# The last block's output path in two halves of 256 columns, and new orders of calls

### Which function is being tuned?

```python
xn = layernorm(x)                                # 256 channels
z, xBC, dt = split(xn @ W_in)                    # 512, 768, 8
xBC = silu(causal_conv(xBC, conv_w) + conv_b)    # 4 taps
X, B, C = split(xBC)                             # 8 heads of 64, states of 128
y = ssd(X * dt, dt * a, B, C) + X * D            # decay products and states
y = y * silu(z)
y = y * rsqrt(mean(y * y) + eps) * rms_w
h = xn + y @ W_out                               # 512 -> 256
out = x + layernorm(h) * ln_g + ln_b + tanh(xn @ F1 @ F2 @ F3 + bias)
```

### What was edited?

For the last block, `sum_y`, `apply_gate`, `transpose_y`, `y_high`, `y_low` and `out_project` become pairs of calls on 256 columns each. The transposes of the first half go to `zf_bank`, those of the second to `conv0`, in place of `yd_bank`. The six output products of the first half wait for its low part alone. The order of the calls in all four lists is new.

```diff
+        half_bank = (zf_bank, conv0)
...
+            def half_sum_y(i):
+                cols = slice(i * D, (i + 1) * D)
+                dve.wait_ge(yc_in_psum, OB)
+                dve.wait_ge(ty_done, OB)
+                v.tensor_tensor(yd_bank[:, cols], yd_bank[:, cols], t1[:, (OB - 1) % 2, cols], ALU.add).then_inc(half_sum, 1)
+
+            def half_gate_y(i):
+                b, cols = OB - 1, slice(i * D, (i + 1) * D)
+                dve.wait_ge(half_sum, i + 1)
...
+                v.tensor_tensor(yg[:, b % 2, cols], yd_bank[:, cols], gate[:, b, cols], ALU.mult).then_inc(half_gate if i == 0 else yg_done, 1)
+
+            def half_low_y(i):
+                cols = slice(i * D, (i + 1) * D)
+                dve.wait_ge(half_high, i + 1)
+                v.tensor_tensor(ytl[:, (OB - 1) % 2, cols], half_bank[i][:, cols], yts[:, (OB - 1) % 2, cols].bitcast(F32), ALU.subtract)\
+                    .then_inc(half_low if i == 0 else ytl_done, 1)
...
+            def half_high_y(i):
+                b, cols = OB - 1, slice(i * D, (i + 1) * D)
+                act.wait_ge(*((half_t, 1) if i == 0 else (yt_in_psum, OB)))
+                act.wait_ge(o_in_psum, b - 1)
+                s.activation(yts[:, b % 2, cols], half_bank[i][:, cols], ACT.Copy).then_inc(half_high, 1)
...
+            def half_transpose(i):
+
+                pe.wait_ge(*((half_gate, 1) if i == 0 else (yg_done, OB)))
+                take(half_bank[i], ytl_done, OB)
+                for ki in (2 * i, 2 * i + 1):
+                    last = tr(half_bank[i][:, ki * P:(ki + 1) * P], yg[:, (OB - 1) % 2, ki * P:(ki + 1) * P], ident[:, :])
+                last.then_inc(half_t if i == 0 else yt_in_psum, 1)
+
+            def half_out(i):
+                pe.wait_ge(*((half_low, 1) if i == 0 else (ytl_done, OB)))
+                if i == 0:
+                    take(tok0, h_done, OB)
+                for ki in (2 * i, 2 * i + 1):
+                    yh, yl = (t[:, (OB - 1) % 2, ki * P:(ki + 1) * P] for t in (yts, ytl))
+                    mul(tok0[:, 0:D], yh, woh[:, ki], start=ki == 0, stop=False)
+                    mul(tok0[:, 0:D], yh, wol[:, ki], start=False, stop=False)
+                    last = mul(tok0[:, 0:D], yl, woh[:, ki], start=False, stop=ki == KI - 1)
+                if i == 1:
+                    last.then_inc(o_in_psum, 1)
```

The ends of the lists, of GpSimd:

```diff
             last_variance(5)
-            add_input(5)
-            rms_scale(6)
+            last_scale(5)
+            add_input(6)
             rms_scale(7)
-            last_scale(5)
             last_variance(6)
-            add_input(6)
             last_scale(6)
+            last_variance(7)
             add_input(7)
-            last_variance(7)
             last_scale(7)
```

of DVE, ScalarE and TensorE:

```diff
-            sum_y(7)
-            apply_gate(7)
+            half_sum_y(0)
+            half_gate_y(0)
+            half_sum_y(1)
+            half_gate_y(1)
             last_h(6)
+            half_low_y(0)
             last_gain(5)
+            half_low_y(1)
+            output(5)
             last_stats(6)
             last_sums(6)
-            y_low(7)
-            output(5)
             last_gain(6)
             last_h(7)
...
+            half_high_y(0)
+            half_high_y(1)
             square(7)
-            y_high(7)
             branch(7)
...
             y_diag(7)
             out_project(6)
-            transpose_y(7)
+            half_transpose(0)
+            half_transpose(1)
+            half_out(0)
+            half_out(1)
             branch_project(7)
-            out_project(7)
```

And the start of TensorE's list, as one example of the new orders:

```diff
             warm(0)
             warm(1)
+            warm(2)
             transpose_x(0, 0)
             transpose_x(0, 1)
-            warm(2)
             warm(3)
-            dt_project(0)
+            warm(4)
             transpose_x(1, 0)
             transpose_x(1, 1)
-            warm(4)
-            warm(5)
+            dt_project(0)
             conv_project(0, 4)
             conv_project(0, 0)
```

More of the change, by code:

```diff
@@ L758, in _ @@
             valid_dt(2)
+            norm_variance(9)
+            decay_exponents(2)
+            weigh_front(3, 0)
             halo(6)
-            decay_exponents(2)
-            add_bias(8)
+            halo(7)
+            late_rows()
             combine(2)
+            c_low()
+            weigh_front(3, 1)
+            weigh_front(3, 2)
             run_on(2, 5)
-            halo(7)
+            norm_scale(9)
             run_on(2, 4)
             run_on(2, 3)
-            norm_scale(9)
+            halo(8)
             run_on(2, 2)
@@ L1381, in _ @@
+            tap(9, 2, 0)
+            tap(9, 3, 0)
+            tap(9, 3, 1)
             weigh(1, 1)
-            tap(9, 2, 0)
+            last_h(0)
+            tap(9, 3, 2)
+            branch_bias_low()
+            weigh(2, 0)
             tap(9, 2, 1)
-            scale_off(1)
-            last_h(0)
+            sum_y(1)
             tap(9, 2, 2)
-            tap(9, 3, 0)
-            sum_y(1)
             apply_gate(1)
-            weigh(2, 0)
+            x_times_dt(2)
+            new_state(1)
@@ L1391, in _ @@
             dt_relu(5)
-            new_state(1)
-            branch_bias_low()
-            tap(9, 3, 1)
-            x_times_dt(2)
-            tap(9, 3, 2)
+            last_stats(0)
             weigh(2, 1)
             y_low(1)
-            last_stats(0)
+            last_sums(0)
+            softplus_reciprocal(5)
+            tap(10, 4, 0)
+            scale_off(2)
+            tap(10, 4, 1)
+            tap(10, 4, 2)
+            causal(3)
+            new_state(2)
             tap(10, 5, 0)
-            scale_off(2)
@@ L1420, in _ @@
-            y_low(2)
+            apply_gate(2)
             scale_off(3)
             last_sums(1)
+            x_times_dt(3)
+            tap(10, 0, 0)
+            tap(10, 0, 1)
+            new_state(3)
             weigh(3, 1)
+            tap(10, 0, 2)
+            y_low(2)
+            causal(4)
+            tap(10, 1, 0)
             tap(10, 1, 1)
-            tap(10, 0, 0)
+            weigh(4, 0)
+            tap(10, 1, 2)
+            sum_y(3)
+            apply_gate(3)
+            tap(10, 2, 0)
@@ L1443, in _ @@
-            tap(10, 2, 0)
-            y_low(3)
-            low_rows(5)
-            output(1)
-            weigh(5, 0)
-            tap(10, 2, 1)
-            tap(10, 2, 2)
-            new_state(4)
-            tap(10, 3, 0)
-            sum_y(4)
-            last_h(3)
-            apply_gate(4)
+            scale_off(4)
+            causal(5)
+            y_low(3)
+            x_times_dt(4)
+            tap(10, 3, 0)
+            tap(10, 3, 1)
+            tap(10, 3, 2)
+            output(1)
@@ L1455, in _ @@
+            tap(10, 2, 1)
+            last_sums(2)
+            weigh(5, 0)
+            tap(10, 2, 2)
+            low_rows(5)
+            last_h(3)
+            sum_y(4)
+            last_stats(3)
+            apply_gate(4)
+            last_sums(3)
+            new_state(4)
+            last_gain(2)
+            last_gain(3)
             weigh(5, 1)
-            tap(10, 3, 1)
-            last_stats(3)
             x_times_dt(5)
             y_low(4)
-            tap(10, 3, 2)
+            output(2)
@@ L1461, in _ @@
+            scale_off(5)
             causal(6)
-            scale_off(5)
+            last_h(4)
+            last_stats(4)
             weigh(6, 0)
-            output(2)
-            last_h(4)
-            last_sums(3)
             sum_y(5)
+            x_times_dt(6)
+            new_state(5)
             apply_gate(5)
-            new_state(5)
-            last_gain(3)
             weigh(6, 1)
-            x_times_dt(6)
-            last_stats(4)
+            scale_off(6)
+            causal(7)
@@ L1474, in _ @@
             y_low(5)
-            causal(7)
-            scale_off(6)
+            last_sums(4)
+            output(3)
             weigh(7, 0)
             x_times_dt(7)
+            new_state(6)
             sum_y(6)
-            last_sums(4)
             apply_gate(6)
-            new_state(6)
-            output(3)
             weigh(7, 1)
+            last_gain(4)
             y_low(6)
             scale_off(7)
-            last_gain(4)
             last_h(5)
             last_stats(5)
+            last_sums(5)
@@ L1717, in _ @@
             conv_in(1, 4)
+            f_high(0)
+            f_high(1)
+            bt_out(0)
             conv_silu(0, 1)
-            bt_out(0)
             conv_in(1, 0)
-            norm_apply(4)
-            conv_silu(1, 2)
+            sums_out(0)
+            x_copy(0, 0)
             conv_in(1, 1)
-            sums_out(0)
-            conv_in(1, 2)
             high_part(3, 0)
             high_part(3, 1)
+            norm_apply(4)
+            conv_in(1, 2)
+            conv_silu(1, 2)
@@ L1833, in _ @@
             x_copy(6, 1)
+            out_high()
+            high_part(9, 1)
+            sums_out(3)
+            conv_silu(7, 2)
             conv_in(8, 4)
-            sums_out(3)
```

(86 more changed lines are left out.)

702 lines of the change are left out of this document (333 added, 369 removed).

### Where does the old version spend its time?

The page is one execution under the profiler, slowest core; times in us unless marked ns, Lnnn a source line. Parts: engine busy times, 40 slices in busy tenths (PEclk is TensorE's granted clock), DMA queues, the critical chain, the costliest instruction groups (busy, mean ns, idle before and its releaser), DMA issues.

```text
span 223.3 us, 4220 instructions; the slowest of 8 cores (222.4 to 223.3 us)
## 1 busy us (share of the span) xinstructions
PE 201.3 (90%) x1184; PEld 162.6 (73%) x1184; DVE 189.0 (85%) x413; ACT 184.4 (83%) x337; POOL 146.1 (65%) x310
## 2 busy tenths in 40 slices
PE   0559979999999999998999999999999999999980
PEld 0227968768678969757877767798888888888880
DVE  1386999999999998999996657898989999979994
ACT  2367999999999999996959999999998699697430
POOL 7432173946789487721968478735489796998872
PEclk9999999999999999999999999999999999999999
DMA  4997504002021000000000000000000000000002
GB/s 96 240 311 199 106 0 142 4 1 72 0 70 47 4 3 0 0 3 0 0 0 4 0 0 4 0 1 0 3 1 0 26 0 23 1 26 0 26 25 70
DMA packets 8618, 8.45 MB, mean 38 GB/s; under 512 B 658, under 2 KB 8340, under 8 KB 8596
## 3 DMA queue, kind: packets, MB, share of 16 engines
q1 hardware_dynamic: 8452, 8.14, 13.3%
q10 hardware_dynamic: 144, 0.05, 0.1%
HBM read 7.14 MB, written 1.05 MB: 37 GB/s over the span
## 4 chain that ended last, share of the span: by engine, by line
PE 55%; DVE 18%; issue 8%; ACT 7%; POOL 5%; DMA 3%; SPq 1%; POOLq 0%; ACTq 0%; DVEq 0%
PE conv L1963 14%; DVE u L966 12%; PE zf_bank L1963 8%; PE yd_bank L2139 6%; PE tok L1963 5%; PE st_bank L2062 4%; DMA xin<-in_x_dram 3%; PE st_bank L2146 3%; PE st_bank L2152 3%; PE tok L2045 2%; ACT u L1611 2%; PE tok L2130 2%; PE tok L2114 2%; PE yd_bank L2158 1%; ACT L1624 1%
## 5 line engine op out<-in xcount | busy, mean ns | idle before, releaser
L966 DVE SCALAR_TENSOR_TENSOR u<-conv,smalls,u 128x384 f32<-128x384 f32 (+1 forms) x174 | 102.1, 597 | 14.4 <-ACT u L1611 11.3
L1963 PE MATMUL conv<-xhl,wh 128*128 128x388 f32 (+1 forms) x232 | 63.9, 358 | 3.8 <-DVE u L966 2.2
L1963 PEld LDWEIGHTS conv<-xhl,wh 128*128 128x128 f32 x232 | 39.4, 188 | 15.1 <-issue 11.7
L1611 ACT ACTIVATE u<-conv,smalls 128x384 f32<-128x384 f32 (+1 forms) x58 | 38.0, 659 | 6.9 <-PE conv L1963 6.4
L1963 PE MATMUL conv<-xhl,wl 128*128 128x388 f32 (+1 forms) x116 | 38.7, 333 | 0.0
L556 POOL TENSOR_TENSOR xw<-xr,wts 128x512 f32<-128x512 f32 x24 | 24.9, 1043 | 17.2 <-ACT xr L1632 16.8
L1624 ACT ACTIVATE xs<-u 128x768 f32<-128x768 f32 (+3 forms) x36 | 24.8, 700 | 0.7 <-DVE u L966 0.5
L2062 PE MATMUL st_bank<-xw,bt 128*128 128x512 f32 x48 | 23.2, 592 | 0.0
L1963 PEld LDWEIGHTS conv<-xhl,wl 128*128 128x128 f32 x116 | 21.8, 188 | 0.0
L1548 ACT ACTIVATE xn<-xin,shift,rs 128x256 f32<-128x256 f32 x32 | 16.9, 597 | 3.7 <-POOL shift L399 3.5
L922 DVE BATCH_NORM_STATS2 st<-xin 128x6 f32<-128x256 f32 x32 | 11.6, 414 | 9.0 <-DMA xin<-in_x_dram 8.9
(11 more groups left out here) (196 smaller groups left out, 494.2 us busy)
## 6 DMA issues: line engine op xcount, KB each, us to landing
xin<-in_x_dram SPq DMA_DIRECT2D x9, 384.0 KB, 5.2
out_dram<-obuf SPq DMA_DIRECT2D x8, 128.0 KB, 1.7
lay<-in_w_in_dram SPq DMA_DIRECT2D x2, 256.0 KB, 5.3
lay<-in_w_in_dram SPq DMA_DIRECT2D x1, 512.0 KB, 6.9
mm<-in_w_out_dram SPq DMA_DIRECT2D x1, 512.0 KB, 6.1
xin<-in_x_dram SPq DMA_DIRECT2D x3, 128.0 KB, 2.4
lay<-in_f1t_dram SPq DMA_DIRECT2D x1, 256.0 KB, 7.7
lay<-in_f2t_dram SPq DMA_DIRECT2D x1, 256.0 KB, 8.1
```

The lines of the kernel that those rows point to most:

```text
L966: v.scalar_tensor_tensor(out=u[:, ct, 0:w], in0=conv_bank(k, ct)[:, at:at + w], scalar=cw[:, ct, t:t + 1], in1=u[:, ct, 0:w], op0=ALU.mult ...
L1611: s.activation(u[:, ct, 0:w], conv_bank(k, ct)[:, LEAD:LEAD + w], ACT.Identity, bias=cb[:, ct:ct + 1], scale=cw[:, ct, HALO:TAPS]).then_in ...
L1963: last = mul(to, a, c, start=i == 0, stop=i == len(pairs) - 1)
```

### How long did it take before?

| what | value |
|---|---|
| time, median of 3 runs | 226.15 us (226.14 to 226.21) |
| the profiled execution's own time | 225.05 us |
| its span on the slowest core | 223.3 us (all cores 222.4 to 223.3) |
| busy: PE, DVE, ACT, POOL | 201.3, 189.0, 184.4, 146.1 us |
| PE busy in 8 to 16, 16 to 24, 24 to 40 us | 5.50 of 8, 7.15 of 8, 14.22 of 16 us |
| PE busy in 40 to 80, 80 to 120, 120 to 160 us | 38.53, 38.73, 39.46 of 40 us |
| PE busy in 160 to 200, 200 to 212.7 us | 40.00 of 40, 12.70 of 12.70 us |
| PE busy in 212.7 to 223.3 us | 4.60 of 10.60 us |
| last block's output products on PE | from 216.35 to 218.04 us |
| `last_h(7)` starts, last `output` starts | 218.07 us, 220.60 us |
| `last_gain` of 256 columns (L1127) | 0.47 us |
| last block's `last_variance`, `last_scale` (POOL) | 0.45 us from 219.31, 0.68 us from 219.84 |

### What happened to the run time?

Run time went up by 1.2%.

| | before | after |
|---|---|---|
| device time, median us (runs) | 226.0 (6, 225.0 to 226.21) | 229.74 (6, 226.9 to 230.35) |
| after : before | | 1.0125, 95% interval 1.0089 to 1.0161 |
| end of y of the last block, core 0 | 212.19 | 214.43 |
| from there to the start of the last output call, core 0 | 7.90 | 7.92 |

Both were timed in six runs. The change makes the kernel slower, by 0.9 to 1.6 per cent in the ratio.

A forecast was written before the change was run, and what follows sets the result against it. TensorE was taken to bound the kernel from 160 us to the last decay product, then a tail of engines waiting in turn. From 226.0 us, about 0.15 off the tail and 0.4 from the orders gave 225.6 us, range 224.5 to 226.9.

The forecast's parts named there:

- TensorE has no free time ahead of the tail, and the tail is a chain through all engines: From 160 us to the last decay product TensorE is never free; behind it DVE, TensorE, ScalarE and GpSimd wait in turn.
- The split is worth 0.85 us: Last block's tail after y: half steps end the last six output products near 4.5 us, normalization before at 5.37.
- The moved residual gives back 0.72 us: GpSimd adds block 7's residual between its last two small steps, on the path to the last store: 0.72 us lost.
- The tail nets 0.15 us: Tail after the last block's y: the split's gain less the moved residual's cost, about 0.15 us gained.
- I expect 0.4 us from this, with little certainty: New call orders ahead of the tail: 0.4 us gained, where TensorE idles about 5 us from 24 to 160 us.
- The other side: New order starves TensorE mid-kernel by 0.5 us more, residual's 0.72 us eats the split's gain: 226.7 us; chance of slower 0.31.

### Why was the prediction wrong?

The prediction was 225.6 us, in a range of 224.5 to 226.9; the kernel took 229.74, where the one before took 226.0.

**The main cause is the new orders of calls, not the split of the last block.** They cost twice. First, the new orders of the second half make TensorE later on every core: with the start of the lists as before and only the orders behind 118 us and the last block changed, the kernel took 228.42 us against 225.84 (ratio 1.0092, interval 1.0062 to 1.0122), the cores whose clock did not fall 2.1 us later, of which 0.55 is a wait that joining the two sets of lists made. With the last block whole again on top of that it took 228.61 against 226.25, so it is not the split. In the changed kernel itself the same stretch of TensorE's work, from the middle to the end of the last decay product, takes 97.2 us where it took 95.7. Second, the new first calls let a core's clock fall: with only TensorE's first calls changed, the kernel took 227.4 us against 225.84, and 24 of 80 cores had a fallen clock while the others ended when they had ended before. In the profile of the changed kernel one core idles 3.33 us ahead of the second chunk's transposes, then works at a granted clock of 0.50 for 4 us and for parts of the two stretches beside them (means 0.61 and 0.68), and is 3.6 us behind the other seven to its end. The slowest core is the time.

Point by point:

- *TensorE has no free time ahead of the tail, and the tail is a chain through all engines.* Right, and it is why a loss of TensorE ahead of it goes straight into the time: in the seven cores without a fall the spans grew by 1.4 to 2.4 us in the profiles; 1.4 to 1.5 of that is TensorE's stretch from the middle to the last decay product, and the tail behind it kept its length (7.90 and 7.92 us).
- *The split is worth 0.85 us.* It was worth 0.65: the last block's normalization starts 4.72 us after y in place of 5.37, not 4.5. The half steps took what was put down for them (0.43, 0.39, 0.42 us), and the output products ended at 4.34; what the sum left out is that DVE still had block 6's gain then, so that the normalization waited for DVE and not for the products.
- *The moved residual gives back 0.72 us.* It gave back 0.67. The call took 0.97 us and the last scale behind it 0.54 in place of 0.68.
- *The tail nets 0.15 us.* It netted 7.92 − 7.90 = 0.02 us lost. The size was near because both terms are small, and the split's gain was put 0.2 us too high.
- *"I expect 0.4 us from this, with little certainty"*, of the new orders. This is the step that failed, in sign and size. It was argued from the idle time that the old orders left (5 us in small pieces) as if an order that is new filled it. In its place the runs showed a loss on all cores of 1.5 us in the second half and one of up to 3.6 us on a core with a fallen clock. The diff did show one thing that could have been priced: the first dt product, the only work of TensorE in its longest gap, was moved out of that gap, and a filler group went away behind it.
- *The other side: 0.5 us more idle time in the middle, 226.7 us.* The direction was that of the measured loss; the size was a third of the 1.5 us, and the clock was not thought of. In two of six executions no clock fell, and they took 226.9 and 227.0 us: that is what the orders cost without the clock, at the upper end of the range.

What stays open is which of the late calls costs the time. One piece is seen: at 141 us TensorE waits 0.6 us for GpSimd's last weighed block, which now stands behind two calls that it was ahead of before. When those calls were put back, with what they read, this wait went and larger ones came (231.6 us). The other 0.9 us is not placed. The number of times that TensorE changes from products of 512 columns to another kind in this stretch also rose, from 29 to 34, and no run prices that by itself, nor does one exchange the late list of one engine alone.

The loss hardly shows in TensorE's busy time: in 118 to 146 us of core 2 TensorE shows 0.57 us idle before and 0.72 after, a difference of 0.15. The same calls of core 0, summed by their starts in 118 to 125, to 133, to 140 and to 146 us, took 0.17 + 0.15 − 0.80 + 1.56 = 1.1 us more (1.1 on core 2 too). The Trainium skill, page "Perfetto Trace Analysis", in its opening note, calls the busy time of matmuls a bad metric for judging how close a kernel is to its limit, because matmuls are pipelined; the trace agrees, with 0.15 against 1.1 us. The loss is seen by setting the start of each call against its start before.

### What carries over to other kernels?

When a change touches the order of calls on several engines, price the orders first: set start against start for the same calls, and look at which engine's long call now stands ahead of one that the bottleneck waits for. The orders here fit the lists that they came with: joined with the old lists at another point, or put back in part, they made waits of 1.2 to 2.1 us of their own in three of the seven runs. And calls that look free may not be: with only the dt product and the filler groups of TensorE's first gaps moved, 24 of 80 cores had a fallen clock where 12 of 176 had one before, and the slowest of eight cores sets the time.

### What did the runs show of the hardware?

The granted clock fell on some cores and not on others in the same execution of the same program. In the traces with the new first calls of TensorE, idle times of 3.33, 3.43 and 3.44 us ahead of the second chunk's transposes were each followed by a clock of 0.50, and so were two gaps of 1.79 and 1.90 us close behind each other with short work between; the cores with 1.25 to 2.60 us there kept 1.00. The length of the gap does not settle it alone: with the old first calls, a gap of 1.54 us on one core, and one of 1.39 with one of 1.55 behind it on another, were followed by 0.50 for some 4 us, while more than twenty cores with a gap of 1.54 or 1.55 us at that place kept 1.00. In the changed kernel the core with the long gap is one whose second chunk came late: its statistics began at 12.41 us, on the others at 10.69 to 11.34. The kernel before is not free of the fall, only less prone: in 22 executions of it, 12 of 176 cores had a clock of 0.985 to 0.987. The Trainium skill, page "TensorE: Matmul & The Clock Gate", section "What's actually happening", says that the clock gate passes half of the clock's pulses when idle and all when busy, with nothing between these two. The trace agrees: the core that fell shows 0.50 in 20 to 22 and in 22 to 24 us, 1.00 in 26 to 28, and 0.61 and 0.68 only in the two stretches in which the clock changes.

The residual add of 128 x 256 on GpSimd took 0.72 to 0.74 us beside DVE calls that read a PSUM bank, and 0.97 in the changed kernel's tail beside DVE's gain, which reads two SBUF tiles. With the split and the new ends of the lists put into the kernel before, the two met again, and they took 1.01 us on GpSimd and 0.95 on DVE, where that DVE call takes 0.47 to 0.51 elsewhere. It is not always GpSimd that pays: in the kernel before, an add beside DVE's output call, which reads two SBUF tiles as well, kept its 0.73 us, and the DVE call took 0.97 in place of 0.48. The Trainium skill, page "SBUF — State Buffer", section "Who interferes with whom", says that a DVE instruction with two SBUF inputs contends with a GpSimd instruction that reads SBUF; the trace agrees, with 0.97 against 0.72 us on GpSimd and 0.97 against 0.48 on DVE.
